# Gating tiles in PSUM, first normalisation on VectorE, and new instruction orders in an attention and mixture-of-experts block on 8 cores

### What is the reference?

```python
# x: (32, 256, 128) float32; 16 heads of 8; 16 experts of 64, top 2; shared expert of 256
xn = (x - mean(x)) / sqrt(var(x) + 1e-5)
# attention
xq, xk, xv = xn @ wq.T, xn @ wk.T, xn @ wv.T          # heads of 8
xq, xk = rope(xq), rope(xk)
probs = softmax(xq @ xk.T / sqrt(8))                  # per head, 256 x 256
attn = (probs @ xv) @ wo.T
# experts
gates = softmax(xn @ Wg.T)
scores, inds = top_k(gates, 2); scores /= sum(scores)
h = silu(xn @ We_gate.T) * (xn @ We_up.T)             # all experts
y = sum over the two picked experts of scores * (h @ We_down.T)
shared = (silu(xn @ Ws_gate.T) * (xn @ Ws_up.T)) @ Ws_down.T
out = x + attn + y + sigmoid(xn @ Wsg.T) * shared
```

### What was edited?

The small tiles of the gating (`top`, `top_at`, `top_atf`, `pair_w`, `picked_w`) of batches 0 and 1 move into the bank `pv_bank`; those of batches 2 and 3 share a tile in SBUF. The clearing of `pv_bank` moves from a VectorE memset at the start to two products of zeros ahead of the first `pv`. The gap is computed per half of the tokens by an operation with a scalar operand, and the weighting by the second pair weight is fused with the sum of the gates. Batch 0 is normalised by VectorE from mean and rstd; its eps is added on GpSimd, and ScalarE's `moment.0` and `xn.0` and the `centre` of batch 0 are gone. The split of wqk is a step in VectorE's list, after `xn.0`. All orders are new; their beginnings and TensorE's and VectorE's ends are shown.

```diff
 PE_ORDER = """
-warm.0 warm.1 warm.2 warm.3 warm.4 warm.5 warm.6 warm.7 warm.8 warm.9 warm.12 warm.10 xnT.0 warm.13 warm.11
-warm.14 warm.15 rope.0.0 rope.0.1 vg.0 warm.16 xnT.1 warm.17 up.0 up.1 vg.1 rope.1.0 gates_b.0.3 gates_b.0.0
-gates_b.0.1 up.2 warm.18 xnT.2 up.3 gates_b.0.4 warm.19 warm.20 gates_b.0.2 vg.2 up.4 up.5 rope.2.0 up.6 up.7
-warm.21 down.0 scan.0.0 scan.0.1 up.8 scan.0.2 down.1 scan.0.3 down.2 scan.0.4 scan.0.5 up.9 scan.0.6 scan.0.7
...
-down.32 wo.2 down.33 up.39 down.34 down.35 down.36 outT.3 down.37 down.38 down.39 wo.3
+warm.0 warm.1 warm.2 warm.3 warm.4 warm.5 warm.6 warm.7 warm.8 warm.9 xnT.0 warm.12 warm.10 warm.13 warm.11
+warm.14 warm.15 vg.0 rope.0.0 warm.16 rope.0.1 xnT.1 warm.17 warm.18 warm.19 up.0 up.1 rope.1.0 vg.1 gates_b.0.3
+gates_b.0.0 up.2 gates_b.0.1 gates_b.0.4 up.3 xnT.2 up.4 gates_b.0.2 up.5 rope.2.0 up.6 up.7 vg.2 scan.0.0
+scan.0.1 up.8 scan.0.2 warm.20 warm.21 scan.0.3 up.9 scan.0.4 scan.0.5 down.0 down.1 scan.0.6 up.10 scan.0.7
...
+wo.2 down.34 down.35 outT.3 down.36 down.37 wo.3 down.38 down.39
 """
 ACT_ORDER = """
-pad.0.1 moment.0 xn.0 xnT.0 pad.0.0 moment.1 round.0 vg.0 xn.1 parts.0.1 xnT.1 gap_tanh.0 parts.0.3 round.1
...
+pad.0.1 xnT.0 pad.0.0 vg.0 moment.1 round.0 xn.1 round.1 parts.0.1 xnT.1 gap_tanh.0 parts.0.3 moment.2 tanh.0
...
 DVE_ORDER = """
-norm.0.0 norm.0.1 norm.1.0 norm.1.1 rope.0.0 rope.0.1 parts.0.0 gating.0.0 split.0 gating.0.1 gating.0.2
-parts.0.2 gating.0.3 norm.2.0 gating.0.4 gating.0.5 norm.2.1 gating.0.6 parts.0.4 norm.3.0 rope.1.0 hidden_u.0
...
-hidden_u.39 wo.2 y.3 wo.3
+norm.0.0 norm.0.1 xn.0 split_wqk norm.1.0 norm.1.1 rope.0.0 gating.0.0 rope.0.1 gating.0.1 parts.0.0 gating.0.2
+split.0 parts.0.2 norm.2.0 gating.0.3 norm.2.1 parts.0.4 gating.0.4 gating.0.5 gating.0.6 rope.1.0 gating.1.0
...
+out.3 wo.2 wo.3 y.3
 """
 POOL_ORDER = """
-pad.1.1 pad.1.0 rstd.0 xnT_low.0 rstd.1 xnT_low.1 rstd.2 split.1 sin.1 parts.1.0 split.2 parts.1.2 split.3
...
+pad.1.1 rstd.0 xnT_low.0 pad.1.0 rstd.1 xnT_low.1 rstd.2 split.1 sin.1 split.2 parts.1.0 split.3 parts.1.2
...
+PSUM_GATINGS = 2
+NORMED_ON_DVE = 1
...
+        small = {"top": 8 * T, "top_at": 8 * T, "top_atf": 2 * T, "pair_w": 3 * T,
+                 "picked_w": E * T}
+        gap, gap_tanh, picked = sb("gap", [P, T, 1]), sb("gap_tanh", [P, T, 2]), sb("picked", [P, T, 2, E])
+        scratch, at = sb("scratch", [P, sum(small.values())]), 0
+        gating_in_sbuf, gating_in_psum = {}, {}
+        for name, n in small.items():
+            for place, tile in ((gating_in_sbuf, scratch), (gating_in_psum, pv_bank)):
+                place[name] = tile[:, at:at + n].rearrange("p (t c) -> p t c", t=T)
+            at += n
+
+        def gating_tiles(b):
+            return gating_in_psum if b < PSUM_GATINGS else gating_in_sbuf
...
                 elif name == "pv":
...
-                        pe.wait_ge(pv_cleared, 1)
+                        pe.wait_ge(gates_done, PSUM_GATINGS)
+                        for at in range(0, 512, WARM_COLS):
+                            mm(pv_bank[:, at:at + WARM_COLS], warm_zeros[:, 0:P], warm_zeros[:, :], start=True, stop=True)
...
+            def normed(b):
+                dve.wait_ge(rstd_done, b + 1)
+                for t in range(T):
+                    v.tensor_scalar(xn[:, t, :], xin[:, b, t, :], moments[:, t, 0:1], rstd[:, t:t + 1], ALU.subtract,
+                                    ALU.mult).then_inc(first_xn_done, 1)
...
-                    v.tensor_tensor(gap[:, :, :], top[:, :, 0:1], top[:, :, 1:2], ALU.subtract).then_inc(gap_done, 1)
+                    for t in range(T):
+                        v.tensor_scalar(gap[:, t, :], top[:, t, 0:1], top[:, t, 1:2], None, ALU.subtract)\
+                            .then_inc(gap_done, 1)
...
-                    v.tensor_tensor(picked_w[:, :, :, :], picked[:, :, :, :],
-                                    pair_w[:, :, 0:2].unsqueeze(3).to_broadcast([P, T, 2, E]), ALU.mult)\
-                        .then_inc(picks_done, 1)
+                    v.tensor_tensor(picked_w[:, :, :], picked[:, :, 0, :], pair_w[:, :, 0:1].to_broadcast([P, T, E]),
+                                    ALU.mult).then_inc(picks_done, 1)
...
-                    v.tensor_tensor(gates[:, :, :, 0:GATE_ROWS - 1],
-                                    picked_w[:, :, 0, :].rearrange("p t (g c) -> p t g c", g=GATE_SETS),
-                                    picked_w[:, :, 1, :].rearrange("p t (g c) -> p t g c", g=GATE_SETS), ALU.add)\
-                        .then_inc(gates_done, 1)
+                    for t in range(T):
+                        last = v.scalar_tensor_tensor(
+                            gates[:, t, :, 0:GATE_ROWS - 1], picked[:, t, 1, :].rearrange("p (g c) -> p g c", g=GATE_SETS),
+                            pair_w[:, t, 1:2], picked_w[:, t, :].rearrange("p (g c) -> p g c", g=GATE_SETS),
+                            ALU.mult, ALU.add)
+                    last.then_inc(gates_done, 1)
...
-            v.memset(pv_bank[:, :], 0.0).then_inc(pv_cleared, 1)
...
                 elif name == "norm":
                     norm(*index)
-                    if index == [0, 1]:
-                        split_wqk()
+                elif name == "xn":
+                    normed(*index)
+                elif name == "split_wqk":
+                    split_wqk()
...
                 elif name == "rstd":
                     (b,) = index
-                    pool.wait_ge(var_eps_done, b + 1)
-                    if b > 0:
-                        pool.wait_ge(xn_done, T * b)
+                    if b < NORMED_ON_DVE:
+                        pool.wait_ge(moments_done, T * (b + 1))
+                        g.tensor_scalar(var_eps[:, :], moments[:, :, 1], EPS, None, ALU.add).then_inc(first_var_done, 1)
+                        pool.wait_ge(first_var_done, 1)
...
```

More of the change, by code:

```diff
@@ L108 @@
 PE_ORDER = """
-warm.0 warm.1 warm.2 warm.3 warm.4 warm.5 warm.6 warm.7 warm.8 warm.9 warm.12 warm.10 xnT.0 warm.13 warm.11
-warm.14 warm.15 rope.0.0 rope.0.1 vg.0 warm.16 xnT.1 warm.17 up.0 up.1 vg.1 rope.1.0 gates_b.0.3 gates_b.0.0
-gates_b.0.1 up.2 warm.18 xnT.2 up.3 gates_b.0.4 warm.19 warm.20 gates_b.0.2 vg.2 up.4 up.5 rope.2.0 up.6 up.7
-warm.21 down.0 scan.0.0 scan.0.1 up.8 scan.0.2 down.1 scan.0.3 down.2 scan.0.4 scan.0.5 up.9 scan.0.6 scan.0.7
-up.10 scan.0.8 down.3 scan.0.9 max.0.0 up.11 scan.0.10 down.4 scan.0.11 down.5 down.6 scan.0.12 xnT.3 up.12
@@ L114 @@
[L114 to L128, removed]
@@ new lines @@
+up.11 scan.0.8 down.2 max.0.0 down.3 down.4 scan.0.9 scan.0.10 up.12 xnT.3 scan.0.11 up.13 scan.0.12 scan.0.13
+down.5 main.0.0 main.0.1 scan.0.14 down.6 scan.0.15 main.0.2 down.7 scan.1.0 main.0.3 main.0.4 scan.1.1 up.14
+max.0.1 main.0.5 main.0.6 down.8 down.9 scan.1.2 main.0.7 rope.3.0 up.15 scan.1.3 pv.0.0 scan.1.4 scan.1.5 up.16
+scan.1.6 main.0.8 main.0.9 down.10 scan.1.7 scan.1.8 main.0.10 up.17 main.0.11 max.1.0 main.0.12 down.11
+scan.1.9 up.18 scan.1.10 down.12 down.13 scan.1.11 main.0.13 scan.1.12 up.19 scan.1.13 main.0.14 scan.1.14
@@ new lines @@
+main.0.15 up.20 down.14 scan.1.15 main.1.0 scan.2.0 main.1.1 up.21 scan.2.1 max.1.1 main.1.2 pv.0.1 main.1.3
+main.1.4 scan.2.2 up.22 scan.2.3 main.1.5 main.1.6 down.15 scan.2.4 main.1.7 scan.2.5 up.23 scan.2.6 main.1.8
+main.1.9 scan.2.7 down.16 scan.2.8 main.1.10 pv.1.0 max.2.0 scan.2.9 main.1.11 up.24 vg.3 scan.2.10 out.0
+main.1.12 up.25 main.1.13 scan.2.11 main.1.14 scan.2.12 up.26 main.1.15 scan.2.13 main.2.0 up.27 scan.2.14
+scan.2.15 pv.1.1 scan.3.0 main.2.1 main.2.2 max.2.1 up.28 down.17 main.2.3 scan.3.1 scan.3.2 up.29 main.2.4
@@ new lines @@
+scan.3.3 down.18 down.19 scan.3.4 outT.0 out.1 main.2.5 main.2.6 scan.3.5 up.30 main.2.7 scan.3.6 up.31 pv.2.0
+scan.3.7 main.2.8 main.2.9 wo.0 up.32 scan.3.8 scan.3.9 up.33 outT.1 scan.3.10 main.2.10 scan.3.11 down.20
+down.21 max.3.0 main.2.11 main.2.12 scan.3.12 down.22 main.2.13 scan.3.13 down.23 scan.3.14 down.24 main.2.14
+main.2.15 scan.3.15 up.34 main.3.0 main.3.1 max.3.1 pv.2.1 main.3.2 main.3.3 up.35 up.36 main.3.4 main.3.5 out.2
+down.25 main.3.6 main.3.7 down.26 down.27 main.3.8 main.3.9 pv.3.0 main.3.10 main.3.11 up.37 main.3.12 wo.1
@@ L130 @@
+main.3.13 down.28 down.29 main.3.14 main.3.15 up.38 up.39 pv.3.1 outT.2 down.30 down.31 down.32 out.3 down.33
+wo.2 down.34 down.35 outT.3 down.36 down.37 wo.3 down.38 down.39
 """
 ACT_ORDER = """
-pad.0.1 moment.0 xn.0 xnT.0 pad.0.0 moment.1 round.0 vg.0 xn.1 parts.0.1 xnT.1 gap_tanh.0 parts.0.3 round.1
-round.2 moment.2 vg.1 tanh.0 gates_b.0.3 tanh.1 xn.2 gates_b.0.0 gates_b.0.1 tanh.2 round.3 parts.1.1 xnT.2
-gates_b.0.4 gap_tanh.1 tanh.3 parts.1.3 round.4 tanh.4 tanh.5 tanh.6 tanh.7 gates_b.0.2 moment.3 vg.2 tanh.8
@@ L136 @@
[L136 to L145, removed]
@@ L146 @@
-tanh.35 main.3.8 main.3.9 main.3.10 main.3.11 tanh.36 main.3.12 main.3.13 main.3.14 main.3.15 heads_t.3.0
-tanh.37 tanh.38 heads_t.3.1 outT.2 tanh.39 outT.3
```

(81 more changed lines are left out.)

19 lines of the change are left out of this document (15 added, 4 removed).

### What does the profiler show before the change?

How to read it: one execution, slowest core, us unless ns; L and a number is a source line. 1 busy time by engine, 2 the same in 40 slices (tenths; PEclk the granted TensorE clock), 3 DMA queues, 4 the chain that set the end, 5 groups by cost and what they waited for, 6 DMA issues and landing times.

```text
span 124.0 us, 3241 instructions; the slowest of 8 cores (123.6 to 124.0 us)
## 1 busy us (share of the span) xinstructions
PE 116.0 (94%) x1130; PEld 97.0 (78%) x1130; DVE 95.8 (77%) x262; ACT 78.4 (63%) x198; POOL 60.6 (49%) x76
## 2 busy tenths in 40 slices
...
DMA packets 7692, 12.34 MB, mean 100 GB/s; under 512 B 1660, under 2 KB 5884, under 8 KB 6908
## 3 DMA queue, kind: packets, MB, share of 16 engines
...
q10 hardware_dynamic: 256, 0.03, 0.2%
...
HBM read 9.91 MB, written 2.15 MB: 97 GB/s over the span
## 4 chain that ended last, share of the span: by engine, by line
PE 83%; DVE 6%; POOL 4%; issue 3%; ACT 1%; POOLq 0%; DVEq 0%
PE gu_bank L440 22%; PE y_bank L592 13%; PE pv_bank L536 12%; PE a_bank L501 12%; PE v_bank L511 10%; DVE neg_max L865 4%; PE a_bank L490 4%; PE v_bank L440 3%; POOL rows L937 2%; PE a_bank L478 2%; PE v_bank L548 1%; PE v_bank L565 1%; PE y_bank L449 1%; PE v_bank L520 1%; PE a_bank L556 1%
## 5 line engine op out<-in xcount | busy, mean ns | idle before, releaser
L975 POOL TENSOR_TENSOR hidden<-hidden,gates_b 128x256 f32<-128x256 f32 x40 | 28.3, 735 | 44.8 <-DMA gates_b<-gates_dram 41.8
L704 ACT ACTIVATE probs<-a_bank 128x512 f32<-128x512 f32 x64 | 36.5, 598 | 16.4 <-PE a_bank L501 15.2
L865 DVE TENSOR_REDUCE neg_max<-v_bank 128x2 f32<-128x512 f32 x64 | 42.3, 684 | 3.9 <-PE v_bank L511 3.2
L440 PE MATMUL gu_bank<-xnT_high,weights_high 128*128 128x256 f32 x80 | 25.4, 317 | 0.0
L592 PE MATMUL y_bank<-const,hidden 128*128 128x128 f32 x160 | 23.2, 274 | 0.0
L511 PE MATMUL v_bank<-rows 123*128 123x256 bf16 x128 | 22.6, 274 | 0.3 <-DVE neg_max L865 0.2
L501 PE MATMUL a_bank<-rows 125*128 125x256 bf16 x128 | 22.5, 273 | 0.0
L440 PE MATMUL gu_bank<-xnT_low,weights_high 128*128 128x256 f32 x80 | 22.5, 282 | 0.0
L440 PE MATMUL gu_bank<-xnT_high,weights_low 128*128 128x256 f32 x80 | 22.5, 281 | 0.0
L592 PEld LDWEIGHTS y_bank<-const,hidden 128*128 128x128 f32 x160 | 20.5, 191 | 0.3
L879 DVE SCALAR_TENSOR_TENSOR act<-tanh,gu_bank 128x256 f32<-128x256 f32 x30 | 12.1, 412 | 6.4 <-ACT tanh L732 6.4
...
## 6 DMA issues: line engine op xcount, KB each, us to landing
...
```

Source lines behind the costliest of these rows:

```text
L440: last = mm(dst, w[i], x_parts[j], start=(n == 0), stop=(n == len(PASSES) - 1))
L704: act_fn(probs[:, n % PB, :, :], src[:, :].rearrange("p (t s) -> p t s", t=T), ACT.Exp, scale=SCALE).then_inc(a_free, 1)
L865: v.tensor_reduce(neg_max[:, half, at, :], src[:, :].rearrange("p (t k) -> p t k", t=T), AX_X, ALU.max, negate=True).then_inc(v_free, 1)
L975: g.tensor_tensor(at, at, gates_b[b % DEPTH][:, min(ch, PAIRS), :], ALU.mult).then_inc(hidden_done, 1)
```

### What were the times without the change?

| what | value |
|---|---|
| time, median of 3 | 125.86 us (125.66 to 126.1) |
| profiled execution: time | 125.76 us |
| profiled execution: span of the slowest core | 124.0 us (cores 123.6 to 124.0) |
| TensorE matmul (PE) busy | 116.0 us, 94% |
| VectorE (DVE) busy | 95.8 us, 77% |
| ScalarE (ACT) busy | 78.4 us, 63% |
| GpSimd (POOL) busy | 60.6 us, 49% |
| TensorE on the chain that ended last | 83% of the span |

### Faster or slower?

New time over old: 0.9942, so faster.

The kernel after takes 125.41 us (median of 6 runs, 124.62 to 125.55) against 125.86 us before: a ratio of 0.9942, 95% interval 0.9915 to 0.997. Timed again beside the experiments it took 124.78 us (4 runs, 124.41 to 125.49) against 125.88 us: 0.9897, interval 0.9863 to 0.9932. The profiled execution took 124.62 us, its slowest core spans 122.8 us.

The account below looks back on a forecast made before the run. TensorE was taken to bound the kernel from about 13 us; 0.3 us from an earlier dense stretch, 0.2 us from fewer fillers and 0.1 us from avoided waits made 0.6 us off 125.86, so 125.3 us (124.3 to 126.4, 8 in 10).

Parts of the forecast that it names:

- the 0.2 us for fewer filler products: Ahead of the end: two `warm` steps fewer save 0.45 us, clearing pv_bank costs 0.23 us; net 0.2 us.
- the freed VectorE is off TensorE's path, worth 0.1 us: Around 20 us: PSUM tiles free 2 to 3 us of VectorE, perhaps avoiding 0.1 us of waits.
- TensorE has hardly any gaps, and its real work is not reduced: From about 13 us: TensorE busy 69.48 of 70 us between 25 and 95 us, its real work unchanged.
- The feared side, new gaps in the middle: Middle: new orders open gaps; ten waits of 0.15 us would make 126.8 us; slower by over 0.3% given 0.21.
- the start of the dense stretch gains 0.3 us: Before about 13 us: dense stretch begins 0.3 us earlier, most of the earlier transposes' gain being lost before it.
- The first transposes: At the start: about 1.4 us earlier, with one memset ahead, no centre, and normalisation on VectorE.
- rope: At the start, in VectorE's new list: 0.7 us earlier, but two gating steps ahead of split.0.
- the first expert product wait for the first weight split: At the start: the first `up` waits for split.0, which ended at 12.79 us in the old kernel.
- batch 1's normalisation and transposes: At the start: batch 1's transposes, at 12.59 us after 1.29 us of idleness, should come some 0.7 us earlier.
- The end: After the dense stretch: only the order of the last two additions changes, worth nothing.

### Why was the prediction right in its number, and where its steps failed?

The forecast was 125.3 us and faster; 125.41 us was measured. The number is close by luck, because misses cancel: a gain of about 1.0 us in TensorE's waits was not foreseen, nor a loss of about 0.8 us by the clock in most executions; and a start forecast 0.3 us earlier came 0.36 us later on the slowest core, against 0.27 us less at the end. Of the sum only the 0.2 us for fewer filler products measured as forecast.

**Main cause.** TensorE's stretch from its first expert product to its last matmul, the dense stretch, shrank from 107.7 to 106.5 us, and 0.98 of the 1.2 us lies between the 9th and the 13th expert chunk, at 28 to 37 us. There TensorE computes the scores of batch 0 in two alternating banks, and VectorE frees a bank only after a maximum of 0.68 us. In the old order 9.37 us passed for 8.27 us of products; in the new order 7.73 us for 7.61 us. Up to the 12th chunk VectorE was busy all the time in both (6.36 of 6.42 us, 4.89 of 4.89 us), but the old order gave TensorE only 0.67 us of products for each score and the new one 0.80 us, where VectorE took 0.80 and 0.82 us for one, its other work included. With only half the keys read in these maxima, the old kernel's waits from the 9th to the 12th chunk fell from 1.07 to 0.17 us, which shows whose waits they were. The new orders removed them, not the tiles: they stayed away (0.11 us) with all gating tiles in SBUF. Which of the moved steps did it was not tried one by one.

**Orders and tiles are needed together.** With the new code under the old orders the dense stretch was 108.4 us, with the waits in place. With the new orders but all gating tiles in SBUF it was 109.7 us or more, and the kernel took 129.05 us, as new waits came ahead of the 9th chunk. Only both give 106.5 us.

**Forecast: the freed VectorE is off TensorE's path, worth 0.1 us.** The relief was forecast at 2 to 3 us and was 3.6 us: the gating operations of batch 1 kept VectorE busy for 5.7 us before and for 2.1 us after, and the cast of 4 elements fell from 1.17 to 0.16 us. (VectorE's busy time from 18 to 25 us fell from 6.32 to 3.83 us, but other steps moved as well.) Its price was the step that failed most. It showed no gain under the old orders, and is worth 3.2 us of the dense stretch under the new ones, since TensorE without it waits for gates and for hidden values queued behind them. The slow rows are tiny operations with all operands in SBUF while GpSimd is busy (6.87 of the 7 us from 18 to 25 us before). In the same old kernel the cast of batch 0, at 13.12 us, took 0.17 us; GpSimd stood idle from 10.98 to 13.79 us. Two fused operations with two SBUF inputs took 1.29 us while GpSimd worked on SBUF tiles, and 0.38 us with one of the inputs in PSUM, GpSimd again at work. Not every such operation is slow: in the old kernel the second one that writes `pair_w` took 0.16 us at 22.78 us with GpSimd busy. So the traces show where the operations are slow, but not by what; no run varied GpSimd's work alone.

**Forecast: TensorE has hardly any gaps, and its real work is not reduced.** The products were counted rightly, and so were the fillers (8 became 4 and 2 for the clearing: 0.22 us). But from 69.48 busy us in 70 it was concluded that no waits stood there to be closed. A matmul row of 0.28 us starts a new one each 0.12 us, so a modelled busy time covers short waits: the profile's list of waits named 0.4 us where the starts of the products show 1.1 us. The page before held a sign: VectorE's maxima were 4% of the chain that ended last. The feared side, new gaps in the middle, did not come with the whole set of orders. It is real for a half-made one: moving the 12th expert chunk ahead of two scores in the old kernel, to fill these waits, left VectorE dry for 0.89 us and cost 0.9 us.

**Forecast: the start of the dense stretch gains 0.3 us.** On average over the cores it gains 0.06 us (12.84 to 12.78 us), and on the slowest it loses 0.36 us (13.00 to 13.36 us). The first transposes came 1.0 us earlier there, not 1.4 us. Then the products with the value and gating weights, now ahead of rope, began at 8.27 us on the slowest core, where the profile names no releaser, at 8.05 us on core 0 after a wait of 0.38 us for DMA'd constants and at 7.27 us on core 3 after one of 0.16 us, so that rope began 0.15 us earlier on the slowest core and not 0.7 us. The path was misread as well. The forecast had the first expert product wait for the first weight split; in the old kernel that split was done 0.2 us ahead of it, and the chain that ended last ran through batch 1's normalisation and transposes. These came 0.8 us earlier (12.59 to 11.80 us) where 0.7 us was forecast, but the split, with rope hardly earlier and two gating steps ahead of it, ended 0.4 us later, at 13.21 us, and it now decides the start. Before, all cores began within 0.21 us; now they differ by 1.0 us, and the slowest sets the time. That a clearing on VectorE and two memsets on GpSimd hid before how late the data came is my reading of the traces, not tried. Under the old orders the new code began at 12.57 us on nearly all cores, so it is the new order of the start that lost this.

**The end.** From the last matmul to the end of the span 3.24 us became 2.97 us on the slowest cores, where no change was forecast; 0.07 us of it is that only one addition is left behind the last product. The rest, behind that addition, I did not trace.

**Not in the forecast at all: the clock.** In 6 of 10 executions one core's mean clock was 0.982 to 0.986, and these took 124.98 to 125.55 us against 124.41 to 124.62 us. In one such trace TensorE had been idle for 1.66 us before 11.96 us, and from 13.3 us its granted clock was 0.50 for about 3.4 us, with products 0.21 us apart and not 0.12 us; the dense stretch grew by 1.2 us on that core alone. With six more filler steps, four in that idle time and two ahead of the first expert product, none of 40 cores fell and the kernel took 124.67 us, though on another chip. The kernel before had 1.3 us of idleness at the same place and no core under 0.995 in its executions of 125.66 to 126.32 us; with its start and half the keys one core was at 0.986 once, in an execution of 141.79 us. Idleness of this length does not settle it alone: of two cores that had been idle for 1.66 and 1.67 us at the same place one fell and one did not, and in the profiled execution of the kernel after three cores idle for 1.67 to 1.68 us there kept a mean clock of 0.998 or more. That the idleness causes the fall is my reading of the fillers and of the order in the traces; what else decides was not tried.
